# Attention block on eight cores: value matmuls moved in nine pairs of steps, a later GpSimd wait, longer warm-ups

## The diff under test

In nine pairs of steps, listed in `LIGHT`, TensorE does the value matmuls of step T-2 in each step instead of two steps' in the odd one. GpSimd's first addition of a section waits for all of VectorE's additions of the section before, where it waited for the first of them. `TENSOR_TILES` of section 5 goes from 1 to 0, so VectorE adds its last tile. One `bound` job goes from step 12 to 13, behind a value projection. The warm-up in front of the prologue has 21 products for 16, the one after the mean 3 for 2, and the one on rows 9 rounds for 6.

```diff
-WARM_UPS = {None: 16, ("mean",): 2}
+WARM_UPS, WARM_ROUNDS = {None: 21, ("mean",): 3}, 9
...
-GPS_TILES, TENSOR_TILES = 2, (0, 1, 0, 0, 0, 1, 0, 2)
+GPS_TILES, TENSOR_TILES = 2, (0, 1, 0, 0, 0, 0, 0, 2)
...
     (8, ("norm", "k", 0, 1, 0)), (8, ("k", 1, 1, 0)), (10, ("norm", "k", 1, 1, 0)), (10, ("sums", 1)),
-    (12, ("bound", 1, 0)), (12, ("v", 0, 1)), (14, ("v", 1, 1)), (16, ("q", 0, 0, 1)), (18, ("sums", 2)),
+    (12, ("v", 0, 1)), (13, ("bound", 1, 0)), (14, ("v", 1, 1)), (16, ("q", 0, 0, 1)), (18, ("sums", 2)),
...
+LIGHT = (10, 18, 26, 34, 42, 48, 50, 56, 58)
...
                             if S > 0 and h == 0:
-                                pool.wait_ge(added_v, ADDED[S - 1] + 1)
+                                pool.wait_ge(added_v, ADDED[S])
...
-                        nc.tensor.matmul(banks[j][:, :], rows[:, P * i:P * i + P], rows[:, 0:HALF], start=True, stop=True)
+                        nc.tensor.matmul(banks[j][:, :], rows[:, P * (i % MB):P * (i % MB) + P], rows[:, 0:HALF], start=True, stop=True)
...
                 if job == ("var",):
-                    warm_up_rows(6)
+                    warm_up_rows(WARM_ROUNDS)
...
-                    if T >= LAST_STEP - 1:
+                    if T >= LAST_STEP - 1 or T // 2 * 2 in LIGHT:
                         values(T - 2)
                     elif T % 2 == 1 and T >= 3:
                         values(T - 3)
```

## What the kernel has to compute

```python
xn = _group_norm(x, gn_scale, gn_bias).reshape(B, Cc, N)          # B=16, Cc=256, N=1024
q = jnp.einsum('oc,bcn->bon', wq, xn) + bq[None, :, None]         # k and v likewise
q = q.reshape(B, NUM_HEADS, d, N)                                 # 8 heads, d=32
attn = jnp.einsum('bhcn,bhcm->bhnm', q, k) * (1.0 / jnp.sqrt(jnp.float32(d)))
attn = jax.nn.softmax(attn, axis=-1)
out = jnp.einsum('bhnm,bhcm->bhcn', attn, v).reshape(B, Cc, N)
out = jnp.einsum('oc,bcn->bon', wo, out) + bo[None, :, None]
return x + out.reshape(B, Cc, H, W)
```

## The kernel as it stood

| what | value |
|---|---|
| median of 3 runs | 227.69 us (227.6 to 228.57) |
| the profiled execution, its own time | 228.66 us |
| its span on the slowest core (7) | 226.9 us |
| spans and mean granted clock, cores 0 to 3 | 224.5 (0.992), 225.9 (0.977), 224.0 (0.992), 226.2 (0.977) us |
| the same, cores 4 to 7 | 225.4 (0.985), 224.0 (0.992), 226.7 (0.984), 226.9 (0.976) us |
| busy on core 7: PE, DVE, ACT, POOL | 211.6, 189.5, 163.4, 63.1 us |
| granted clock of core 7, 14 to 18 us | 0.50 |
| the same, 131 to 155 us | 0.93 |
| core 7, chain that ended last | PE 66%, DVE 18%, issue 7%, ACT 3%, DMA 3% |

### One profiled run, no edit

The page is one execution under the profiler, slowest core; times in us unless marked ns, Lnnn a source line. Parts: engine busy times, 40 slices in busy tenths (PEclk is TensorE's granted clock), DMA queues, the critical chain, the costliest instruction groups (busy, mean ns, idle before and its releaser), DMA issues.

```text
span 226.9 us, 3309 instructions; the slowest of 8 cores (224.0 to 226.9 us)
## 1 busy us (share of the span) xinstructions
PE 211.6 (93%) x1214; PEld 112.1 (49%) x1214; DVE 189.5 (84%) x220; ACT 163.4 (72%) x175; POOL 63.1 (28%) x31
## 2 busy tenths in 40 slices
PE   7799899999889999999999599999998999899991
PEld 7757785453355535553655135553653355344440
DVE  3485889999999969998999979987995599679661
ACT  2266389899948878998788739997777777777501
POOL 8517654100900082007100830026004400450000
PEclk9959999999999999999999969999999999999999
DMA  6934543232200030333000212341003000300112
GB/s 133 312 123 185 189 185 141 109 134 82 98 0 0 3 142 0 139 139 142 3 0 3 92 46 80 117 159 66 3 0 95 0 0 3 94 0 0 61 34 92
DMA packets 10260, 18.17 MB, mean 80 GB/s; under 512 B 1152, under 2 KB 2304, under 8 KB 10240
## 3 DMA queue, kind: packets, MB, share of 16 engines
q1 hardware_dynamic: 10096, 17.64, 22.6%
q10 hardware_dynamic: 144, 0.26, 0.4%
HBM read 3.22 MB, written 2.10 MB: 23 GB/s over the span
## 4 chain that ended last, share of the span: by engine, by line
PE 66%; DVE 18%; issue 7%; ACT 3%; DMA 3%; SPq 1%; POOL 0%; DVEq 0%; ACTq 0%; POOLq 0%
PE st L893 22%; PE po L908 20%; DVE acc_v L697 9%; PE pj L773 6%; PE pj L834 6%; DMA xs<-x 3%; PE pj L804 3%; PE st L834 2%; ACT probs L483 2%; DVE scaled L558 2%; PE pj L958 1%; PE po L804 1%; DVE gn L530 1%; DVE by_head L575 1%; PE pj L860 1%
## 5 line engine op out<-in xcount | busy, mean ns | idle before, releaser
L483 ACT ACTIVATE probs<-st,neg_bound 128x1024 f32<-128x1024 f32 x128 | 136.9, 1114 | 36.9 <-PE st L893 33.6
L697 DVE TENSOR_TENSOR acc_v<-acc_v,probs 128x2048 f32<-128x2048 f32 x36 | 84.3, 2342 | 1.0
L893 PE MATMUL st<-qs,ks 128*128 128x512 f32 x256 | 80.2, 426 | 3.7 <-ACT probs L483 2.9
L393 POOL TENSOR_TENSOR acc_g<-probs 128x1024 f32<-128x1024 f32 x16 | 44.1, 2780 | 123.7 <-ACT probs L483 106.9
L893 PEld LDWEIGHTS st<-qs,ks 128*128 128x128 f32 x256 | 42.8, 190 | 51.1 <-ACT probs L483 29.0
L908 PE MATMUL po<-probs,v 128*32 128x512 f32 x512 | 62.0, 600 | 0.0
L908 PEld LDWEIGHTS po<-probs,v 128*32 128x32 f32 x512 | 13.4, 109 | 31.3 <-issue 29.6
L697 DVE TENSOR_TENSOR acc_v<-acc_g,probs 128x2048 f32<-128x2048 f32 x8 | 18.3, 2284 | 0.0
L617 DVE STREAM_TRANSPOSE scratch<-pj 128x512 f32<-128x512 f32 x7 | 5.0, 711 | 10.2 <-PE pj L804 10.2
L669 DVE TENSOR_REDUCE norms<-pj 128x1 f32<-128x512 f32 x12 | 8.2, 685 | 3.3 <-PE pj L860 3.3
L412 ACT ACTIVATE part_h<-pj,vec 128x512 fp32r<-128x512 f32 x13 | 9.0, 690 | 2.0 <-PE pj L834 1.9
(11 more groups left out here) (141 smaller groups left out, 216.2 us busy)
## 6 DMA issues: line engine op xcount, KB each, us to landing
qs<-part_h SPq DMA_DIRECT2D x16, 256.0 KB, 2.5
ks<-part_h SPq DMA_DIRECT2D x12, 256.0 KB, 2.6
qs<-part_l SPq DMA_DIRECT2D x8, 256.0 KB, 2.4
ks<-part_l SPq DMA_DIRECT2D x6, 256.0 KB, 2.4
out<-xs SPq DMA_DIRECT2D x3, 512.0 KB, 4.3
xs<-x SPq DMA_DIRECT2D x4, 256.0 KB, 4.4
xs<-x SPq DMA_DIRECT2D x1, 1024.0 KB, 8.9
ks<-oh SPq DMA_DIRECT2D x4, 256.0 KB, 3.2
```

The costliest lines, as they stand in the source:

```text
L393: nc.gpsimd.tensor_tensor(acc_g[:, hs, :], probs[:, (T - 1) % RING, hs, :], probs[:, T % RING, hs, :], ALU.add).then_inc(added_g, 1)
L483: nc.scalar.activation(probs[:, T % RING, 2 * h:2 * h + 2, :], st[h][:, :, :], ACT.Exp, bias=neg_bound[:, g:g + 1], scale=SCALE).then_inc( ...
L697: nc.vector.tensor_tensor(acc_v[:, :, :], before[:, :, :], probs[:, T % RING, :, :], ALU.add).then_inc(added_v, 1)
L893: ins = nc.tensor.matmul(st[e][:, j, :], ks[0:K, g, 2 * e + j, P * m:P * m + P], qs[0:K, g, 2 * e + j, HALF * h:HALF * h + HALF], start=Tr ...
```

## Measured

Change in run time: +1.5%.

| | before | after |
|---|---|---|
| median | 227.66 us | 231.8 us (231.46 to 231.98, 4 runs) |
| ratio | 1 | 1.0146, 95% interval 1.0111 to 1.0181 |
| profiled execution, its own time; span of its slowest core | 228.66; 226.9 us (core 7) | 231.46; 229.6 us (core 4) |
| first scores of the latest core | 27.96 us (core 3) | 26.75 us (core 7) |
| start of the first step's scores to that of the last step's, cores 7 and 4 | 184.02 us | 188.68 us |

What follows compares the result with a forecast made beforehand. Limits on the slowest core: TensorE-VectorE links at the start, VectorE near 125 us, ScalarE in the second image's pairs without projections. 1.0 + 2.0 + 3.0 + 0.5 = 6.5 us off 227.7 gives 221.2 us, range 217.8 to 225.0.

Steps and rivals of the forecast that it cites:

- the moved job: The bound job moved from step 12 to 13: perhaps 0.5 us gained.
- split value matmuls and the dropped tile: Second image's pairs without projections: up to 1.0 us for each of about three, dropped tile 0.9 us; 3.0 us counted.
- Pairs that TensorE already fills: Pairs of steps in which TensorE has no gap: splitting their value matmuls was said to give nothing.
- GpSimd's later wait: Near 125 us, VectorE the limit: an addition undisturbed by GpSimd takes about 2.3 us; saves about 2.1 us, 2.0 counted.
- Longer warm-ups: At the start: keeping core 7's clock up gains up to 2.9 us, less their cost; 1.0 us net on slowest core.
- The cost that was feared: At the start: ten more warm-up instructions take about 2.1 us, so the group mean's matmul comes about 1.2 us later.
- The strongest way to a slower time: Clock still falls, warm-ups delay, VectorE waits for GpSimd's sums, gains shrink to 2 us or less: 228.9 us; slower 0.05.

## Review

### Why the prediction was wrong

**The main cause.** The kernel became slower because one small job, `bound` of the first image, was put behind the value projection of step 12 instead of ahead of it. The steps run in pairs, and small jobs of TensorE (projections, the bound, sums) stand between their scores and values. These jobs take two PSUM banks in turn, so each needs the job before last to be read out. With the bound job in between at step 12, the projection of step 14 needed the bank of the bound, which VectorE reads ahead of its addition, in 0.15 us. After the move it needed the bank of the projection of step 12, which VectorE copies behind an addition of 2.29 us. TensorE stood for 3.12 us, the granted clock fell to 0.50, and the pair of steps 14 and 15 took 11.34 us instead of 5.46 on the slowest core and 10.0 to 10.2 on five others. With the bound job alone put back the kernel took 226.84 us instead of 231.8; with the bound job left at its new place and the copy put ahead of the addition it took 226.95; with that move alone made in the kernel before, the one run took 232.57 us against 228.6. In the Trainium skill, "TensorE: Matmul & The Clock Gate", Part 1 (The HAM clock gate), the default state of the clock is the throttled one and activity releases the throttle. The trace agrees: the granted clock was 0.50 behind the pause, at 72 to 78 us, and 1.00 at 80 to 82, with TensorE busy. On the slowest core the pause cost 3.1 us itself and 2.8 us more in matmuls at half clock (the projection 2.73 us for 1.42, two steps' values 2.49 for 1.85, most of the rest in scores).

**The step that failed: the moved job was credited with 0.5 us.** The prediction saw what the move takes away, TensorE's wait for the small product that the bound job needs. That gain is real: the wait was 0.75 us in the kernel before, and with the move alone steps 12 and 13 took 6.32 us instead of 6.84. But the prediction didn't ask which bank the next job then needs, who empties it and how late that engine runs. The rows to look at were in the trace of before: VectorE's copy of the first value projection starts at 73.69 us and takes 0.68, so it ends 3.2 us after the second projection had started at 71.14. An order in which the second waits for the copy costs about that; 3.12 us were measured, and the clock came on top. The term was about +5 us, not -0.5.

**A second step that failed: 3.0 us of gain from split value matmuls and the dropped tile, where 2.7 us of loss were measured (from the first scores to the last step's).** Splitting a pair means that TensorE does one step's values in each of its two steps instead of both in the second. With the bound job put back, an empty list of split pairs took 224.5 us instead of 226.84. The mechanism that was forecast is real and of the forecast size where a pair has a gap: the pairs at 48 and 56 went from 5.5 to 4.6 us. Two things failed. Pairs that TensorE already fills were said to give nothing, and they cost: behind those at 18, 26, 34 and 42 only one step's values stand in front of the next scores, which then wait for ScalarE's exponentials, so that the next job starts 1.39 us after their start instead of 1.04; the steps behind the four pairs lost 1.5 us together. And VectorE was left out: TensorE ran ahead of it at the end and stood 1.20 us for the normalized output of the last section but one, for 0.2 without the split pairs. What makes another 0.1 to 0.7 us each at steps 22, 26, 38, 42, 52 and 58 was not taken apart. The dropped tile was credited with the 0.9 us of sums that TensorE no longer does, but steps 50 to 56 were only 0.1 us shorter for it, and VectorE got one more addition of 2.29 us; with the tile put back on TensorE the kernel took 225.56 us instead of 226.84.

**GpSimd's later wait: 2.0 us forecast, 3 to 4 measured** (ratio 0.983, interval 0.972 to 0.994, alone in the kernel before). The sign and the mechanism were right: VectorE's addition took 4.37 us with GpSimd adding beside it and 2.29 without. The size was too small as only the longer addition was counted. TensorE's stall of 2.44 us and the clock that it cost afterwards went too, so that steps 34 to 36 took 5.46 us instead of 9.26, while 0.3 us were lost at step 12, where the bound's product comes later. In the Trainium skill, "SBUF — State Buffer", section "Who interferes with whom", a VectorE instruction with two SBUF inputs contends with a GpSimd instruction that reads SBUF, and what they share is held as an exclusive lock. The trace agrees: VectorE's addition started 0.16 us behind a GpSimd addition of 2.38 us and took 2.1 us longer than alone, and GpSimd's next addition then took 4.43 us.

**Longer warm-ups: 1.0 us forecast, and the traces fit.** In the profiled execution the latest core reached its first scores at 26.75 us instead of 27.96. No kernel was timed with the warm-ups alone, but the traces of all eight kernels can be sorted by them: with the short ones, in three kernels, the latest core reached its first scores at 28.0 to 28.5 us, and the granted clock fell between 8 and 20 us on 15 of 24 cores; with the long ones, in five kernels, at 26.4 to 26.9 us, and on 2 of 40. The cost that was feared, 1.2 us at the matmul for the group mean, didn't come: that matmul started at 8.96 to 9.45 us after and at 8.67 to 9.46 before. The first warm-up took 7.2 us after and 6.1 before in the mean of the eight cores, so its ten more instructions cost 1.2 us, not 2.1, and TensorE had been idle behind it for 0.4 to 2.4 us.

**The strongest way to a slower time** was named as a clock that falls at the start and a VectorE that waits for GpSimd, 228.9 us. The clock did fall on one core (0.50 at 12 to 14 us), which still reached its first scores 1.0 us sooner than the same core before, and VectorE waited for no sum of GpSimd. The kernel got slower another way: at step 14, by a full bank.

**The sum.** By medians, the later wait, the warm-ups and the dropped tile together gave 4.2 us (224.5 against 228.7), the split pairs took 2.3 back, and the moved job 5.0: 3.1 us slower. The medians of the two kernels differ by 4.1 us, and the interval of their ratio, 1.011 to 1.018, is 2.5 to 4.1 us. The 1 us between the sums is the size of the difference between the medians of the kernel before, 227.66 us beside the changed kernel and 228.6 beside the others. The traces give a closer sum. From the first scores to those of the last step the cores of one execution agree within 0.3 us, except where only some of them lost their clock at a wait:

| kernel | first to last scores, us | difference, us |
|---|---|---|
| before | 184.0 to 184.3 | |
| later wait of GpSimd alone | 180.6 to 180.7 (7 cores) | -3.5 |
| with the tile dropped and longer warm-ups too | 180.9 | +0.2 |
| with the split pairs too | 183.4 (5 cores) | +2.5 |
| with the bound job moved too: the changed kernel | 187.4 to 188.7 | +4.0 to +5.3 |

The cores left out took 182.3 us (one, later wait alone) and 184.9 to 185.0 (three, split pairs). From the kernel before to the changed one these are 3.2 to 4.5 us more; ahead of the first scores the latest core gained 1.2, and the spans of the slowest cores differ by 2.7 us (226.9 and 229.6).

### What to carry to other kernels

Before a job is moved in a list that shares buffers in turn, write down for each job behind it whose buffer it now needs, which engine empties that, and behind what work in that engine's order. A tiny job between two big ones can be what keeps them apart. Issuing work earlier to fill one engine's gaps gains only where the next thing it waits for isn't late as well: count the gain pair by pair, follow it to the next wait, and expect no gain but a possible loss where the engine has no gap.

### What the runs showed of the hardware that was not expected

A tiny VectorE instruction can pay for GpSimd's addition as well: the product for the bound, 128x8 elements, took 0.17 us alone and 2.16 us at 106.75 us, while GpSimd was adding. A VectorE operation of 128x512 with one tensor as input took 1.94 us at 58.18 us beside GpSimd and 0.54 us at 52.35 us alone. Not every instruction pays: a maximum over 128x512 took 0.69 us at 105.84 us beside GpSimd and 0.68 us alone.

The same pause of TensorE, 3.1 or 3.2 us near 70 us on all eight cores, cost 5.7 to 5.9 us by step 16 on three cores and 4.6 to 4.7 us on five. Beyond the pause it is matmuls at half clock: on one of the three the granted clock came back at about 79 us, on one of the five at about 75.
